# Order of the statistics' moments, roots, signs and row copy in a convolution and routing kernel, and a joined norm for its last two images

## What was changed

On VectorE the moments are taken right behind the statistics, ahead of the residual add, and the first keep mask behind the row scales. On ScalarE the roots come ahead of the first signs, and the row copy behind them. The last steps are cut: images 14 and 15 share one chain of moments, root, inverse and shift, image 15's statistics are read from PSUM, and its logits have a place of their own in `psC`. The function `keep_running` is called with 0 turns.

```diff
-LOOP_FIRST, LOOP_END, LAST_PAIR = 4, B // 2 - 1, B // 2 + 3
+LOOP_FIRST, LOOP_END, LAST_PAIR = 4, B // 2 - 1, B // 2 + 1
+WARM_FIRST, WARM_SECOND = 0, 0
...
     # steps()
+    step(LAST_PAIR, 0)
...
     # ScalarE, step()
-                if on5:
-                    (copy rows, as copy_rows below)
                 if on1 or on6:
                     act.wait_ge(s_mom, k)
                 (roots of ln_sm and row_sm)
+                if on3:
+                    if since(img3, 1):
+                        act.wait_ge(s_kp1, img3)
+                        act.wait_ge(s_sg2, img3)
+                    act.wait_ge(s_h1, img3 + 1)
+                    nc.scalar.activation(signs[:, :], act1[:, q3, :], ACT.Sign, bias=limits[:, 0:1],
+                                         accum_out=keep1[:, 0:1]).then_inc(s_sg1, 1)
+                if on5:
+                    copy_rows(img5, q5, use5)
                 if on1:
                     act.wait_ge(s_sc, k)
...
                     nc.scalar.activation(act1[:, q2, :], conv[:, q2, :], ACT.Relu,
                                          bias=fold[:, 8:9], scale=fold[:, 4:5]).then_inc(s_h1, 1)
-                    (the signs of act1[:, q2, :])
+            def copy_rows(img, q, use, logits_of=row_logits):
+                if since(img, 2):
+                    act.wait_ge(s_rows[q], use * 16)
+                for a, tiles in enumerate(BANK_TILES):
+                    act.wait_ge(s_t3, img * 2 + a + 1)
+                    nc.scalar.activation(rows_v[:, q, tiles.start:tiles.stop, 0:C], row_tiles[:, tiles.start:tiles.stop, :], ACT.Copy)
+                nc.scalar.activation(rows_v[:, q, :, C:C + E], logits_of, ACT.Copy).then_inc(s_n3, 1)
     # ScalarE, behind the steps
+            act.wait_ge(s_mom, B + 3)
+            nc.scalar.activation(row_sm[:, 4, :], row_sm[:, 3, :], ACT.Sqrt, ...).then_inc(s_std3, 1)
+            copy_rows(LAST_BUT_ONE, LAST_BUT_ONE % 2, LAST_BUT_ONE // 2)
+            act.wait_ge(s_mom, B + 4)
+            nc.scalar.activation(sm[:, 4, :], sm[:, 3, :], ACT.Sqrt, ...).then_inc(s_std3, 1)
+            act.wait_ge(s_lg, 1)
+            copy_rows(LAST, LAST % 2, LAST // 2, last_logits)
...
     # TensorE, behind the steps
+            pe.wait_ge(s_n3, LAST)
+            pe.wait_ge(s_taken, B * 2)
+            turn_rows(LAST, LAST % 2, last_logits)
             pe.wait_ge(s_n1, B * 2)
-            pe.wait_ge(s_rl, B)
+            pe.wait_ge(s_lg, 1)
...
     # VectorE, step()
-                if on3: (keep1 and pw_masked, first in the step)
                 (inverse, shift, row logits and scales)
+                if on3: (keep1 and pw_masked)
                 if on5: row_stats
                 if on2: (taps)
                 if on0: stats
+                if on0 or on5: (moments_a, moments_b, moments_c)
                 if on3: (keep2 and the residual add x1)
-                if on0 or on5: (moments_a, moments_b, moments_c)
     # VectorE, behind the steps
+            def last_rows():
+                third, second, last = LAST - 2, LAST_BUT_ONE, LAST
+                number = B + 2
+                (inverse, shift, logits and scales of the third from last)
+                dve.wait_ge(s_n3, second + 1)
+                for t in range(TPI):
+                    nc.vector.bn_stats(st[:, t, :], rows_v[:, second % 2, t, 0:C])
+                dve.wait_ge(s_t3, last * 2 + 1)
+                for t in BANK_TILES[0]:
+                    nc.vector.bn_stats(st[:, TPI + t, :], row_tiles[:, t, :])
+                dve.wait_ge(s_lx, 1)
+                for t in BANK_TILES[1]:
+                    ins = nc.vector.bn_stats(st[:, TPI + t, :], row_tiles[:, t, :])
+                ins.then_inc(s_m3, 1)
+                both = columns(True, True)
+                (moments, inverse and shift on both)
+                dve.wait_ge(s_t3, last * 2 + 2)
+                row_logits_of(second, rows_v[:, second % 2, :, C:C + E], ln_sm)
+                row_logits_of(last, last_logits, row_sm).then_inc(s_lg, 1)
+                dve.wait_ge(s_sc, number + 2)
+                finish_rows(second % 2, ln_sm)
+                dve.wait_ge(s_n3, B)
+                finish_rows(last % 2, row_sm)
```

More of the change, by code:

```diff
@@ L41 @@
 DVE_TAPS = len(TAPS) - PE_TAPS
-LOOP_FIRST, LOOP_END, LAST_PAIR = 4, B // 2 - 1, B // 2 + 3
+LOOP_FIRST, LOOP_END, LAST_PAIR = 4, B // 2 - 1, B // 2 + 1
+LAST, LAST_BUT_ONE = B - 1, B - 2
+WARM_FIRST, WARM_SECOND = 0, 0
 ROUNDS = 16
@@ L227, in build @@
         hidden_bank = [psB[:, 0, :], psB[:, 1, :], psC[:, 0, :], psC[:, 1, :]]
+        last_logits = psC[0:P, 0, 0:TPI * E].rearrange("p (t e) -> p t e", e=E)
         row_logits = row_tiles[:, TPI, 0:TPI * E].rearrange("p (t e) -> p t e", e=E)
@@ L272, in build @@
         s_pn = sem("picked_normed")
+        s_lg, s_lx = sem("last_logits"), sem("last_rows_turned")
         ctx.enter_context(nc.allow_low_precision(reason="a partition's counts are whole numbers up to HW: fp16 holds them exactly"))
@@ L293, in _, with store_rows @@
             load_x(1, 1)
+            def store_rows(img, q):
+                sp.wait_ge(s_rl, img + 1)
+                sp.dma_start(rows_t[:, ds(img, 1), :, :].rearrange("p i t c -> p (i t) c"),
+                             rows[:, q, :].rearrange("p (t c) -> p t c", c=ROW)).then_inc(s_rows[q], 16)
             def step(pair, u):
@@ L297, in step @@
                 if on:
-                    sp.wait_ge(s_rl, img + 1)
-                    sp.dma_start(rows_t[:, ds(img, 1), :, :].rearrange("p i t c -> p (i t) c"),
-                                 rows[:, q, :].rearrange("p (t c) -> p t c", c=ROW)).then_inc(s_rows[q], 16)
+                    store_rows(img, q)
                 on, img, q, use = image(pair, u, 1)
@@ L325, in _ @@
             steps(sp, step)
+            for img in range(B - 3, B):
+                store_rows(img, img % 2)
             def load_w(e, q):
@@ L541, in step @@
                                          bias=fold[:, 8:9], scale=fold[:, 4:5]).then_inc(s_h1, 1)
[L542 to L547, removed]
-            steps(act, step)
+            steps(act, step)
+            act.wait_ge(s_mom, B + 3)
+            nc.scalar.activation(row_sm[:, 4, :], row_sm[:, 3, :], ACT.Sqrt, bias=eps_t[0:P, :],
+                                 scale=1.0 / C).then_inc(s_std3, 1)
+            copy_rows(LAST_BUT_ONE, LAST_BUT_ONE % 2, LAST_BUT_ONE // 2)
+            act.wait_ge(s_mom, B + 4)
+            nc.scalar.activation(sm[:, 4, :], sm[:, 3, :], ACT.Sqrt, bias=eps_t[0:P, :],
+                                 scale=1.0 / C).then_inc(s_std3, 1)
+            act.wait_ge(s_lg, 1)
+            copy_rows(LAST, LAST % 2, LAST // 2, last_logits)
             def count_signs(r, last=False):
@@ L676, in conv_taps, with keep_running @@
                 ins.then_inc(s_conv, 1)
+            def keep_running(times):
+                for _ in range(times):
+                    nc.tensor.transpose(psC[:, 0, 0:128], ident[:, :], ident[:, :])
             def step(pair, u):
@@ L715, in step @@
                     turn_weights()
+                    keep_running(WARM_FIRST)
+                if isinstance(img, int) and img == 1:
+                    keep_running(WARM_SECOND)
                 on, img, q, _ = image(pair, u, 4)
@@ L721, in step, with turn_rows @@
                         pe.wait_ge(s_n3, img)
[L722 to L730, removed]
+                    turn_rows(img, q)
+            def turn_rows(img, q, logits_to=row_logits):
+                pe.wait_ge(s_x1, img + 1)
+                for t in range(TPI):
+                    ins = nc.tensor.transpose(row_tiles[:, t, :], x1[:, q, t * P:(t + 1) * P], ident[:, :])
+                    if t == BANK_TILES[0][-1]:
+                        ins.then_inc(s_t3, 1)
+                if isinstance(img, int) and img == LAST:
+                    ins.then_inc(s_lx, 1)
+                for t in range(TPI):
+                    ins = nc.tensor.matmul(logits_to[:, t, :], x1[:, q, t * P:(t + 1) * P], wr_c[:, :],
+                                           start=True, stop=True)
+                ins.then_inc(s_t3, 1)
             steps(pe, step)
+            pe.wait_ge(s_n3, LAST)
+            pe.wait_ge(s_taken, B * 2)
+            turn_rows(LAST, LAST % 2, last_logits)
             pe.wait_ge(s_n1, B * 2)
-            pe.wait_ge(s_rl, B)
+            pe.wait_ge(s_lg, 1)
             pe.wait_ge(s_h2, 2 * B)
@@ L1038, in setup_search, with row_logits_of, finish_rows @@
                 nc.vector.tensor_scalar(half_same[:, :], mod_i[:, :], 0, 0.5, ALU.is_equal, ALU.mult)
+            def row_logits_of(img, raw, scales):
+                lg = logits[:, :].rearrange("p (t k) -> p t k", t=TPI)[:, :, ds(img * E, E)]
+                return nc.vector.tensor_tensor(lg, raw, scales[:, 5, :].unsqueeze(2).to_broadcast([P, TPI, E]), ALU.mult)
+            def finish_rows(q, scales):
+                raw = rows_v[:, q, :, C:C + E]
```

(39 more changed lines are left out.)

## The computation

```python
x = x + conv_block(ln_c(x))     # x: (16, 128, 28, 28); ln_c: over the 128 channels
#   conv_block: depthwise 3x3, batch norm, relu, then a channel whose largest value
#   is under 4.0 is zeroed; pointwise 128x128, batch norm, relu, zeroed under 0.001
t = tokens(x)                   # (16, 784, 128)
n = ln_t(t)                     # over the 128 channels of a token
logits = n.reshape(N, 128) @ Wr            # 8 experts
probs = softmax(logits, axis=0)            # over all 12,544 tokens
vals, idx = top_k(probs.T, 1024)           # 1024 tokens of each expert
h = gelu(n[idx] @ W1 + b1)                 # 128 -> 512
out = scatter_add(vals * (h @ W2 + b2))
x = x + out
```

## Where the time went without the edit

| | |
|---|---|
| median of 3 runs | 504.2 us (503.49 to 507.0) |
| the profiled execution's own time | 508.64 us |
| its span | 506.8 us |
| TensorE matmul busy | 366.9 us, 72% |
| VectorE busy | 317.3 us, 63% |
| ScalarE busy | 255.1 us, 50% |
| GpSimd busy | 158.8 us, 31% |

### Its profile

How to read it: one execution, slowest core, us unless ns; L and a number is a source line. 1 busy time by engine, 2 the same in 40 slices (tenths; PEclk the granted TensorE clock), 3 DMA queues, 4 the chain that set the end, 5 groups by cost and what they waited for, 6 DMA issues and landing times.

```text
span 506.8 us, 7850 instructions
## 1 busy us (share of the span) xinstructions
PE 366.9 (72%) x2459; PEld 251.7 (50%) x2459; DVE 317.3 (63%) x1051; ACT 255.1 (50%) x523; POOL 158.8 (31%) x151
## 2 busy tenths in 40 slices
PE   3778989999889877300226769798795987787575
PEld 2445556555556546200113546475572874376553
DVE  3477888787888685788787484756642223335444
ACT  3368888788888763476502445355354421510000
POOL 4000000000000000000047667888887788636000
PEclk9989999899999895555555897998998895795655
DMA  3356676567765443792002222443534377627998
GB/s 103 118 138 205 191 236 202 182 213 216 236 219 169 149 163 100 237 386 78 0 22 56 56 86 50 92 64 64 79 43 85 103 161 166 126 40 163 291 395 329
DMA packets 39120, 76.19 MB, mean 150 GB/s; under 512 B 7056, under 2 KB 19504, under 8 KB 39088
## 3 DMA queue, kind: packets, MB, share of 16 engines
q1 hardware_dynamic: 26976, 60.56, 38.4%
q0 software_dynamic: 9472, 8.72, 11.0%
q10 hardware_dynamic: 2640, 6.51, 3.3%
HBM read 35.03 MB, written 30.39 MB: 129 GB/s over the span
## 4 chain that ended last, share of the span: by engine, by line
PE 43%; ACT 21%; DVE 16%; issue 11%; DMA 6%; SPq 1%; POOL 1%; ACTq 1%; DVEq 0%; POOLq 0%
PE psC L828 11%; ACT ln_tok L501 6%; PE psB L816 5%; PE psC L673 5%; PE psC L816 4%; PE psB L703 4%; DMA x_pad<-moe_sum_late 4%; ACT act L524 2%; ACT act L540 2%; PE psD L882 2%; ACT rows L482 2%; DVE x_all L1295 2%; PE psB L691 2%; ACT x_in L557 2%; PE psA L795 2%
## 5 line engine op out<-in xcount | busy, mean ns | idle before, releaser
L411 POOL DMA_INDIRECT picked<-token_rows,slot_idx x32 | 31.8, 995 | 262.9 <-issue 262.6
L673 PE MATMUL psC<-x_pad,tap_diag 64*64 64x392 f32 x384 | 73.6, 533 | 8.0 <-issue 4.7
L673 PE MATMUL psC<-hid,tap_turned 64*64 64x392 f32 x384 | 73.6, 533 | 0.0
L828 PEld LDWEIGHTS psC<-w,hid 128*128 128x128 f32 x480 | 55.4, 195 | 3.5 <-issue 1.8
L828 PE MATMUL psC<-w,hid 128*128 128x128 f32 x480 | 56.3, 279 | 1.1 <-ACT hid L605 0.9
L673 PEld LDWEIGHTS psC<-x_pad,tap_diag 64*64 64x64 f32 x384 | 30.0, 143 | 39.9 <-issue 33.7
L501 ACT ACTIVATE ln_tok<-psA,sm 112x128 f32<-112x128 f32 x112 | 40.8, 465 | 9.1 <-DVE sm L966 9.1
L816 PE MATMUL psB<-picked_T,w 128*128 128x512 f32 x64 | 39.9, 758 | 5.5 <-ACT picked_T L585 4.5
L434 POOL DMA_INDIRECT moe_sum_late<-y_rows,slot_idx x24 | 37.5, 1562 | 18.2 <-DVE y_rows L1257 11.2
L1249 DVE TENSOR_TENSOR y_sum<-psC,b_rows 128x512 f32<-128x512 f32 x15 | 10.4, 691 | 52.4 <-PE psC L828 52.4
L605 ACT ACTIVATE hid<-psB,b_T 128x512 f32<-128x512 f32 x32 | 21.7, 686 | 37.1 <-PE psB L816 37.1
(11 more groups left out here) (202 smaller groups left out, 799.8 us busy)
## 6 DMA issues: line engine op xcount, KB each, us to landing
token_rows<-rows SPq DMA_DIRECT2D x16, 422.6 KB, 3.9
x_in<-in_x_dram SPq DMA_DIRECT2D x16, 392.0 KB, 3.3
x_res<-in_x_dram SPq DMA_DIRECT2D x16, 392.0 KB, 4.2
moe_sum<-hid SPq DMA_DIRECT2D x16, 392.0 KB, 4.5
x_all<-x SPq DMA_DIRECT2D x16, 392.0 KB, 3.0
moe_sum_late<-hid SPq DMA_DIRECT2D x16, 392.0 KB, 7.1
out_dram<-act ACTq DMA_DIRECT2D x16, 392.0 KB, 6.2
w<-in_L_ffn_W_dram SPq DMA_DIRECT2D x16, 256.0 KB, 3.4
```

The lines of the kernel that those rows point to most:

```text
L411: nc.gpsimd.indirect_dma_start(out=picked_in[k][:, b, :], out_offset=None, in_=rows_dram, in_offset=bass.IndirectOffsetOnAxis(ap=slot_idx[ ...
L673: ins = nc.tensor.matmul(psC[col * HC:col * HC + HC, half, 0:HALF].rearrange("c (h w) -> c h w", w=W), weights[of, n, :], lines[of, q, dy: ...
L828: ins = nc.tensor.matmul((psA if first else psC)[:, h, b * C:(b + 1) * C], hid[:, f, lo:lo + 128], w2[:, q, f * C:(f + 1) * C], start=(f = ...
```

## Forecast, written ahead of the run

It took the kernel to be bound by a ring each image goes round, not bandwidth or one engine; 7.5 us (loop), 1.5 us (fill and drain steps) and 4 us (end) sum to 13 us, 504.2 to 491; predicted 491.5 us, range 486 to 498.

## Measured

The edit saved 2.6% of the run time.

The changed kernel took 492.43 us, the median of 10 runs (487.25 to 494.71), against 503.97 us of the kernel before in the same measurement (502.49 to 510.02). The two medians lie 11.5 us apart. The ratio, which is formed from the fast runs and not from the medians, is 0.9736, with a 95% interval of 0.969 to 0.9782: faster by 2.6%, some 13 us (11 to 16).

A forecast was written before the change was run, and what follows sets the result against it.

The forecast's parts named there:

- the fill: Before the loop's regular turns: forecast to save 1.5 us together with the drain steps.
- The ring: In the loop, each image's path over ScalarE, TensorE and VectorE sets the turn of 10.54 us; moments would end 1.2 us earlier.
- nearly full with its own work: ScalarE in the loop: its own work leaves about 9.8 us per turn, limiting the gain to 0.7 us.
- TensorE was forecast at about 9.6 us: TensorE in the loop: needs about 9.6 us per turn, with 4.2 us of taps and waits of about 1 us.
- about eleven turns of 0.7 us: In the loop: 0.7 us saved in each of about eleven turns, 7.5 us in all.
- the end: After the last image: statistics from PSUM and one chain for two images start the next stage's turns at about 201, saving 4 us.
- The way in which it could have ended slower: Loop: early roots make ScalarE wait for moments, 0.5 us in 16 turns, ending near 508 us; slower by over 1%: 0.02.

## Review

### Why the prediction was right

The kernel was forecast at 491.5 us (486 to 498) and took 492.43 us. The mechanism held too; of the smaller terms, the one for the fill is not borne out.

**What made it faster, in one sentence.** In every turn of the loop ScalarE no longer waits for the scales, because VectorE takes the moments before the residual add and ScalarE takes the roots before signs and row copy; this shortened the turn from 10.54 to 9.73 us and is the larger part, about 9 of the 13 us, while the shorter drain, run alone, gave 4.2 us (ratio 0.9917, 0.9887 to 0.9948). The 9 us are what is left of the whole beside the drain (500.96 us with the drain alone, 492.43 us with all).

**The ring, and both moves needed.** The prediction said that a ring which each image goes round, over ScalarE (norm and padding), TensorE (turns and pointwise sums) and VectorE (statistics and moments), sets the turn, not bandwidth and not one engine's share of busy time (ScalarE is busy for 50% of the span). That held, and the runs show that it needs both moves. With the drain in place and neither move, the turn is 10.6 us (500.96 us). With the early moments but ScalarE's old order it is 10.6 us (500.67 us). With ScalarE's new order but late moments it is 10.98 us (506.84 us), since ScalarE then waits 1.27 us with work ready behind it. Only together do they give 9.73 us (492.43 us). Two things came along that were not run by themselves: the first keep mask, which moved behind the row scales on VectorE, was in its new place in both runs with one move put back; and the parts of the drain (the joined norm, the statistics from PSUM, the logits' own place) were only run as one.

**The new limit.** ScalarE was forecast to be nearly full with its own work, about 9.8 us in each turn; 9.73 was measured. The length was right, its name was not: ScalarE is busy for 9.03 us of the turn from 99.88 to 109.61, and 0.57 us of the rest are waits for TensorE's turn and pointwise product (0.16 and 0.41 us), which stood in the forecast's 9.8 us as well. It is a ring of ScalarE's work and TensorE's answers. TensorE was forecast at about 9.6 us. Its ring is closer than that: with the first signs over half the columns, ScalarE had 0.32 us less to do, and the turn stopped at 9.69. With five taps instead of six on TensorE, and ScalarE as it is, it stayed at 9.72. With both it fell to 9.39. So behind this change two rings of nearly the same length hold the turn, ScalarE's of 9.73 us and TensorE's of 9.69 us, and what is done to one alone is worth 0.04 us or less in a turn.

**The sum, term by term, in the profiled executions.** Over the twelve turns from the first to the thirteenth residual add the prediction took 7.5 us, for about eleven turns of 0.7 us; it was 7.35 us (127.24 to 119.89). Eight regular turns gave 0.8 us each and the first two 0.9 us together; the two in between gave only 0.1 us, 23.0 us in place of 23.1. Each profile has a turn at half clock there (12.35 us before, 12.51 after), and after the change the next turn took 10.51 us at full clock as well; why, no run shows. So the term came out in part by luck: a gain per turn above the forecast, over fewer turns. For the fill and the drain steps it took 1.5 us; the last three turns gave 1.63 us, but the first residual add came 0.58 us later (38.33, not 37.75), so 1.05 us. In the profiles of the eight kernels this first add lies between 36.78 and 39.78 us, with the new order as with the old, so nothing shows a gain in the fill, and its 0.58 us are no loss that is shown either. This part of the term is not borne out, at little cost. For the end it took 4 us; from the last residual add to the turn of the logits it was 5.44 us (11.86 to 6.42), 4.0 of which the new drain gives with the loop of before. The other 1.4 come with the early moments: with those and ScalarE's old order the stretch was 6.42 us too, with late moments and ScalarE's new order it was 7.86. Everything behind, the search, the experts and the final sums, moved by some 0.15 us only. The sum is 14.0 us, the difference of the two spans, 506.8 and 492.8; it is of single executions, and the timed runs give 11.5 us by the medians and 13 by the ratio.

**The way in which it could have ended slower.** That was ScalarE waiting for the moments in every turn, about 508 us. The mechanism is real: with the moments late it took 506.84 us. In the turn shown it stayed away because statistics and moments end at 99.56 us, just as ScalarE has finished the preceding relu (start 98.54, 1.03 us long, so 99.57). The change rests on this near meeting: moments that came later would be waited for.

**Statistics from PSUM.** In the drain, image 15's statistics are read from PSUM without waiting for the row copy. VectorE's timeline has both kinds side by side:

```profile
186.82 1.44 DVE L1157 BATCH_NORM_STATS2 st<-rows 112x6 f32<-112x128 f32 x7
188.18 0.87 DVE L1160 BATCH_NORM_STATS2 st<-psD 112x6 f32<-112x128 f32 x4
188.97 0.67 DVE L1163 BATCH_NORM_STATS2 st<-psD 112x6 f32<-112x128 f32 x3
```

Seven tiles take 1.44 us from the copied rows, and four and three tiles take 0.87 and 0.67 us from PSUM, some 0.1 us more for the seven. They wait for no copy; image 15's own stands at 191.57, where the new program has it, behind the logits, though ScalarE was idle from 186.2 to 190.5. What reading from PSUM saves by itself was not run. The Trainium skill, "VectorE: DVE Perf Modes", section "Why PSUM operands drop a tier", says that an operand in PSUM holds VectorE to its plain rate for fp32; here the statistics ran at nearly the same rate from SBUF (0.21 us a tile, 0.22 from PSUM), so nothing of weight was lost.

### What to carry to other kernels

When an image's ring passes several engines, follow one image from end to end of the ring and ask of each small operation on it what it needs, and what stands ahead of it only by program order. Moving the producer early pays nothing while its consumer still stands behind other work, and moving the consumer early alone can cost more than it gives. Here, with the new drain in place (500.96 us), the early moments alone left the time where it was (500.67 us), the early roots alone made it 506.84 us, and both made it 492.43 us. After such a change measure which ring is the next one: shortening one ring gives at most its distance to the next, which was 0.04 us here.

### What the runs showed of the hardware

**A turn at half clock among regular ones.** Five of the eight profiles have one or two turns that are longer than their neighbours, most of them 12.3 to 12.5 us, with the old order as with the new. Over such a turn the granted clock is 0.84 to 0.86, in the regular ones 1.00: TensorE ran at half its clock for a part of it. Of the kernel before, busy us of each engine in four stretches, then the granted clock, the DMA share and GB/s:

```profile
85.00:89.90 4.90, 4.80 (x35) 3.95 (x35) 4.46 (x12) 4.22 (x8) 0.00 (x0) 1.00 0.54 141
90.80:91.80 1.00, 0.95 (x12) 0.60 (x16) 0.72 (x4) 1.00 (x4) 0.00 (x0) 1.00 0.09 34
91.90:95.20 3.30, 3.30 (x28) 1.65 (x24) 2.15 (x12) 2.63 (x11) 0.00 (x0) 0.51 1.00 318
95.60:99.00 3.40, 3.05 (x27) 1.66 (x20) 2.18 (x3) 1.07 (x4) 0.00 (x0) 1.00 0.32 112
```

The same stretches of the run with the drain alone, whose loop is that of before:

```profile
90.80:91.80 1.00, 1.00 (x16) 0.56 (x20) 0.80 (x5) 1.00 (x4) 0.00 (x0) 1.00 0.05 19
91.90:95.20 3.30, 3.30 (x43) 1.66 (x33) 2.40 (x13) 2.63 (x10) 0.00 (x0) 1.00 0.98 319
95.60:99.00 3.40, 3.17 (x20) 2.38 (x21) 3.25 (x7) 2.72 (x6) 0.00 (x0) 1.00 0.62 189
```

In the first, TensorE stood idle for 0.91 us, ran at 2.4 GHz for another microsecond, and then for over 3 us at 1.2 GHz (granted clock 0.51 in the stretch), and did 28 matrix products where the other did 43; in the second the idle time at this place was 0.65 us and the clock stayed at 1.00. The turn was 12.35 us in the one and 10.61 us in the other, 1.7 us for one such stretch. The Trainium skill, "TensorE: Matmul & The Clock Gate", section "What's actually happening", says that a gate sets the clock by how busy the engine was, and lists a half and a full rate; these stretches, at 0.51 and 1.00, agree with the two rates. The length of the gap alone doesn't decide it: in the profile after the change a gap of 0.75 us (before 158.91) was followed by half clock, one of 0.76 us (before 89.82) was not. Why one execution had it and the other not isn't shown here. It has a use, though: the span of the run with the drain alone was 496.8 us, 10 us under the 506.8 us of before, where the timed runs give 4.2 us. The profile of before has two such turns, worth 3.6 us together, and the other none. So single spans don't size a change; the timed runs do, and the regular turns.

**A shorter operation gives back less than its share.** The signs took 0.93 us over 784 columns and 0.61 us over 392: half of the columns took away a third of the time. That is 0.82 ns for a column and 0.29 us for each operation. The Trainium skill, "ScalarE: Activation LUTs", section "Rules for kernel authors", gives about 0.3 us for one instruction and about 0.83 ns for an element; the trace agrees.
